# First attention layer: order of the engines' steps, place of the flag check, and row sums divided at the output projection

## What was changed

- ScalarE: the exponentials stand first in the step, for the unit 5 ahead (before: last, 6 ahead); the first two copies of transposed exponentials stand before the counts; moving the output out of PSUM, undivided, is now ScalarE's and stands last.
- TensorE: the flag sum opens the step, for unit 0 (before: closes it, for unit 1); the first two transposes stand before the scores.
- VectorE: the selection is cut in two. `below` (count, and what lies below the threshold) stands first, then `finish` of the unit before, then the rest of `select`, then the statistics. The reciprocals and the output are gone from the step; two semaphores of their own replace uses of `step_done`.
- GpSimd: the first guess stands first, 5 units ahead.
- Output projection: `rsum` of all units is kept, inverted in one instruction, and applied as the rows are gathered, which VectorE does in place of ScalarE.

```diff
...
                     rows = exps[u] if u % TT == 0 else probs[u]
-                    if kb == 0:
-                        pe.wait_ge(kept, ii * UNITS + u + 1)
+                    if kb == 0 and u % TT == 0:
+                        pe.wait_ge(exped, after(ii * UNITS + u + 1))
+                    elif kb == 0:
+                        pe.wait_ge(kept, searched(ii, u) + 1)
                     pe.wait_ge(pT_out[bank], after(c))
                     for j in range(R0):
                         last = nc.tensor.transpose(ps_t[:, bank, j * P:(j + 1) * P],
...
                     .then_inc(unsure_summed, 1)
             def step(has):
-                has(scores, 6)
+                has(sum_unsure, 0)
                 has(turn(0), 0)
                 has(turn(1), 0)
+                has(scores, 6)
                 has(attend(0), 0)
                 has(turn(2), 0)
                 has(attend(1), 0)
                 has(turn(3), 0)
                 has(attend(2), 0)
                 has(attend(3), 0)
-                has(sum_unsure, 1)
             turns(pe, step)
...
                     last = nc.vector.bn_stats(stats[:, slot, j, :], ps_s[:, j, 0:qt * P])
                 last.then_inc(stated, 1)
-            def select(ii, u):
+            def below(ii, u):
                 slot, qt, n = u % SLOTS, u % TT, ii * UNITS + u
                 L = (qt + 1) * P
-                done = [0]
-                def signal(last):
-                    done[0] += 1
-                    last.then_inc(step_done, 1)
-                def settle(last):
-                    signal(last)
-                    dve.wait_ge(step_done, done[0])
                 if qt == 0:
-                    dve.wait_ge(exped, after(n + 1))
-                    nc.vector.reciprocal(rinv[:, slot, :], rsum[:, slot, :]).then_inc(kept, 1)
                     return
-                k = searched(ii, u)
                 dve.sem_clear(step_done)
                 wait_apart(dve, exped, after(n + 1), passed)
-                dve.wait_ge(moved[4], k + 1)
+                dve.wait_ge(moved[4], searched(ii, u) + 1)
                 for j in range(R0):
                     last = nc.vector.tensor_scalar(junk[:, j, 0:L], exps[slot][:, j, 0:L], thr[:, slot, j:j + 1], None,
                                                    ALU.is_ge, ALU.add, accum_out=count[:, slot, 4, j:j + 1])
-                signal(last)
+                last.then_inc(step_done, 1)
...
-                settle(last)
+                last.then_inc(step_done, 1)
+            def select(ii, u):
+                slot, qt, i = u % SLOTS, u % TT, ii * 2 + u // TT
+                L = (qt + 1) * P
+                if qt == 0:
+                    return
+                dve.wait_ge(step_done, 2)
                 nc.vector.tensor_scalar(missing[:], count[:, slot, 4, :], -1.0, float(KEEP), ALU.mult, ALU.add)\
                     .then_inc(step_done, 1)
-                done[0] += 1
                 for j in range(R0):
                     nc.vector.max(top[:, j, 1:TOP + 1], probs[slot][:, j, 0:L])
-                dve.wait_ge(step_done, done[0])
-                last = nc.vector.tensor_tensor(hot[:], iota[:], bcast(missing[:], 2, TOP), ALU.is_equal)
-                settle(last)
+                dve.wait_ge(step_done, 3)
+                nc.vector.tensor_tensor(hot[:], iota[:], bcast(missing[:], 2, TOP), ALU.is_equal).then_inc(step_done, 1)
+                dve.wait_ge(step_done, 4)
                 for side in range(2):
                     last = nc.vector.tensor_tensor(picked[:, :, side, :], hot[:], top[:, :, side:side + TOP], ALU.mult)
-                settle(last)
-                settle(nc.vector.tensor_reduce(bound[:], picked[:], AX.X, ALU.add))
+                last.then_inc(step_done, 1)
+                dve.wait_ge(step_done, 5)
+                nc.vector.tensor_reduce(bound[:], picked[:], AX.X, ALU.add).then_inc(step_done, 1)
+                dve.wait_ge(step_done, 6)
                 nc.vector.scalar_tensor_tensor(out=unsure[:, 0:R0], in0=bound[:, :, 0], scalar=1.0, in1=bound[:, :, 1],
                                                op0=ALU.mult, op1=ALU.is_le,
...
                     row = exps[slot][:, j, 0:L]
                     last = nc.vector.scalar_tensor_tensor(out=probs[slot][:, j, 0:L], in0=row,
                                                           scalar=bound[:, j, 1:2], in1=row, op0=ALU.is_gt,
-                                                          op1=ALU.mult, accum_out=rsum[:, slot, j:j + 1])
-                signal(last)
-                assert done[0] == SELECT_STEPS
...
             def finish(ii, u):
-                slot, qt = u % SLOTS, u % TT
+                slot, qt, i = u % SLOTS, u % TT, ii * 2 + u // TT
                 if qt == 0:
                     return
-                dve.wait_ge(step_done, SELECT_STEPS)
+                wait_apart(dve, selected, searched(ii, u) + 1, passed)
                 wait_apart(dve, unsure_summed, searched(ii, u) + 1, passed)
                 nc.vector.tensor_copy(unsure_int[:], ps_f[0:1, 0:R0 + 1]).then_inc(flagged, 1)
                 wait_apart(dve, flagged, searched(ii, u) + 1, passed)
...
                     with dve.Fori(0, R0) as j:
                         rows_of_head = dve.value_load(unsure_int[0:1, bass.ds(j, 1)])
                         with dve.If(rows_of_head > 0):
-                            select_again(slot, (qt + 1) * P, j)
-                nc.vector.reciprocal(rinv[:, slot, :], rsum[:, slot, :]).then_inc(kept, 1)
-            def output(ii, u):
-                slot, qt, i = u % SLOTS, u % TT, ii * 2 + u // TT
-                bank, c = chunk(ii, u, qt)
-                dve.wait_ge(attended[bank], after(c + 1))
-                dve.wait_ge(kept, ii * UNITS + u + 1)
-                nc.vector.tensor_tensor(o_all[:, i, qt, :].rearrange("p (j d) -> p j d", j=R0),
-                                        ps_o[:, 0:R0 * HD0].rearrange("p (j d) -> p j d", j=R0),
-                                        bcast(rinv[:, slot, :], 2, HD0), ALU.mult).then_inc(scaled, 1)
+                            select_again(i, slot, (qt + 1) * P, j)
+                dve.sem_inc(kept, 1)
             def step(has):
+                has(below, 1)
                 has(finish, 0)
                 has(select, 1)
                 has(statistics, 6)
-                has(output, 0)
-            start_ahead(dve, scaled)
             dve.wait_ge(consts_ready, 6)
             turns(dve, step)
...
                 return stage
             def step(has):
+                has(first_guess, 5)
                 has(move(3), 2)
                 has(move(2), 3)
                 has(move(1), 4)
-                has(first_guess, 6)
                 has(move(0), 5)
             turns(pool, step)
         @block.scalar
         def _(act):
-            start_ahead(act, exped, pT_out)
+            start_ahead(act, exped, pT_out, scaled)
             def exponentials(ii, u):
-                slot, qt, n = u % SLOTS, u % TT, ii * UNITS + u
+                slot, qt, n, i = u % SLOTS, u % TT, ii * UNITS + u, ii * 2 + u // TT
                 L = (qt + 1) * P
                 act.wait_ge(stated, n + 1)
                 for j in range(R0):
-                    sums = {"accum_out": rsum[:, slot, j:j + 1]} if qt == 0 else {}
+                    sums = {"accum_out": rsum[:, i, qt, j:j + 1]} if qt == 0 else {}
                     last = nc.scalar.activation(exps[slot][:, j, 0:L], ps_s[:, j, 0:L], ACT.Exp,
                                                 bias=nmax[:, slot, j:j + 1], **sums)
                 last.then_inc(exped, 1)
...
                     nc.scalar.activation(pT[:, bank, :], ps_t[:, bank, :], ACT.Copy).then_inc(pT_out[bank], 1)
                 return stage
+            def output(ii, u):
+                qt, i = u % TT, ii * 2 + u // TT
+                bank, c = chunk(ii, u, qt)
+                act.wait_ge(attended[bank], after(c + 1))
+                nc.scalar.activation(o_all[:, i, qt, :], ps_o[:, 0:R0 * HD0], ACT.Copy).then_inc(scaled, 1)
             def step(has):
+                has(exponentials, 5)
+                has(probs_out(0), 0)
+                has(probs_out(1), 0)
                 has(count_scores(3), 2)
-                has(probs_out(0), 0)
+                has(probs_out(2), 0)
                 has(count_scores(2), 3)
-                has(probs_out(1), 0)
+                has(probs_out(3), 0)
                 has(count_scores(1), 4)
-                has(probs_out(2), 0)
-                has(probs_out(3), 0)
                 has(count_scores(0), 5)
-                has(exponentials, 6)
+                has(output, 0)
             turns(act, step)
...
+        inverse = m.sbuf("inverse", [P, NB, G0, TT, R0])
+        inverted = m.sem("inverted")
...
-            def gather(b, t):
-                act.wait_ge(turned[t % 2], after(b * 2 + t // 2 - 1))
```

(76 more changed lines are left out.)

## What the kernel has to compute

```python
draft = einsum('bhqd,bhkd->bhqk', qr, kr) + where(qi < ki, neg, 0)
_, draft_indices = top_k(draft, 128)
mask = full(neg); mask[..., draft_indices] = 0; mask = where(qi < ki, neg, mask)
attn = softmax(einsum('bhqd,bhkd->bhqk', qr, kr) / sqrt(16) + mask)
out = einsum('bhqk,bhkd->bhqd', attn, v)
x = layernorm(x + out.reshape(B, Sq, Dm) @ Wo.T)
```

## Baseline

| | us |
|---|---|
| time, median of 3 executions (4107.78 to 4110.86) | 4108.49 |
| profiled execution: its own time | 4110.51 |
| profiled execution: span of the trace | 4108.7 |
| busy in the span: TensorE / VectorE / ScalarE / GpSimd | 3100.0 / 2121.9 / 1864.9 / 1402.0 |

### One profiled run, no edit

One profiled execution on the slowest core, in us unless ns is written; L12 is line 12 of the kernel. 1 busy time (PEld: TensorE's weight loads), 2 busy tenths in 40 slices (PEclk: granted clock), 3 DMA queues, 4 the chain that ended last, 5 costly groups with the idle time before them and its releaser, 6 DMA issues. The chain is left out here.

```text
span 4108.7 us, 51641 instructions
## 1 busy us (share of the span) xinstructions
PE 3100.0 (75%) x14329; PEld 2378.9 (58%) x14329; DVE 2121.9 (52%) x5336; ACT 1864.9 (45%) x4816; POOL 1402.0 (34%) x4637
## 2 busy tenths in 40 slices
PE   7546555465555565456579999989999999999977
PEld 5435454354445555345444444478888888888843
DVE  3366667667766666767672111133344344344345
ACT  3477776577777777577412000032322322322211
POOL 1277666576766666567300000000110110110100
PEclk9855555555555555555569999999999999999988
DMA  5500000000000000000020000010000000000000
GB/s 168 159 16 16 8 16 16 8 16 16 16 16 16 10 14 16 16 8 8 30 83 24 0 0 0 0 47 11 15 26 10 15 26 10 15 26 10 1 25 28
DMA packets 84846, 98.44 MB, mean 24 GB/s; under 512 B 4932, under 2 KB 62664, under 8 KB 82144
## 3 DMA queue, kind: packets, MB, share of 16 engines
q1 hardware_dynamic: 84708, 97.11, 7.4%
HBM read 67.73 MB, written 29.36 MB: 24 GB/s over the span
## 5 line engine op out<-in xcount | busy, mean ns | idle before, releaser
L931 ACT ACTIVATE a_junk_act<-a_exps,a_thr 128x256 bf16<-128x256 f32 (+2 forms) x1536 | 922.5, 608 | 40.1 <-POOL a_thr L894 34.7
L666 PEld LDWEIGHTS a_ps_o<-v_all,a_pT 128*128 128x128 f32 x2560 | 542.6, 316 | 159.6 <-issue 95.8
L666 PE MATMUL a_ps_o<-v_all,a_pT 128*128 (+1 forms) x2560 | 560.4, 363 | 91.0 <-ACT a_pT L944 89.8
L632 PE MATMUL a_ps_s<-a_kT,a_qT 64*128 64x384 f32 (+3 forms) x512 | 118.7, 562 | 574.1 <-ACT a_exps L917 559.9
L1531 POOL TENSOR_TENSOR a_probs<-a_probs,a_rinv 128x1024 f32<-128x1024 f32 x64 | 121.4, 1898 | 1117.6 <-DVE a_rinv L1557 1117.6
L632 PEld LDWEIGHTS a_ps_s<-a_kT,a_qT 64*128 64x128 f32 x512 | 64.1, 308 | 586.8 <-ACT a_exps L917 562.4
L917 ACT ACTIVATE a_exps<-a_ps_s,a_nmax 128x384 f32<-128x384 f32 (+3 forms) x512 | 235.9, 526 | 276.0 <-DVE a_stats L701 258.1
L650 PE MATMUL a_ps_t<-ident_sb,a_probs 128*128 128x128 f32 x1152 | 285.8, 420 | 76.5 <-DVE a_rinv L799 74.9
L1354 PE MATMUL a_ps_p<-a_xT_high,a_w_low 128*128 128x512 f32 (+1 forms) x768 | 316.8, 413 | 6.9 <-DVE a_w_low L1542 6.9
L1357 PE MATMUL a_ps_p<-a_xT_high,a_w_high 128*128 128x512 f32 (+1 forms) x768 | 301.2, 392 | 0.0
L1355 PE MATMUL a_ps_p<-a_xT_low,a_w_high 128*128 128x512 f32 (+1 forms) x768 | 300.6, 391 | 0.0
(11 more groups left out here) (217 smaller groups left out, 6555.5 us busy)
## 6 DMA issues: line engine op xcount, KB each, us to landing
qT_scratch<-p_turned SPq DMA_DIRECT2D x32, 512.0 KB, 3.5
a_qT<-qT_scratch SPq DMA_DIRECT2D x64, 256.0 KB, 2.7
a_loaded<-in_w1T SPq DMA_DIRECT2D x8, 1536.0 KB, 6.4
kT_scratch<-p_turned SPq DMA_DIRECT2D x16, 512.0 KB, 4.7
a_kT<-kT_scratch SPq DMA_DIRECT2D x32, 256.0 KB, 3.5
a_loaded<-in_wo1T SPq DMA_DIRECT2D x8, 1024.0 KB, 4.8
xT_all<-in_qw_gu SPq DMA_DIRECT2D x4, 1376.0 KB, 5.7
p_xT<-in_xT SPq DMA_DIRECT2D x16, 256.0 KB, 2.6
```

Of the source, the lines that this page charges most:

```text
L666: last = nc.tensor.matmul(ps_o[:, j * HD0:(j + 1) * HD0], pT[:, bank, j * P:(j + 1) * P], v_all[:, i, kb, :], start=(kb == 0 and j == 0), ...
L931: last = nc.scalar.activation(junk_act[:, c, j, 0:L], exps[slot][:, j, 0:L], ACT.Sign, bias=thr[:, slot, j:j + 1], scale=-1.0, accum_out=c ...
```

## On the chip

The kernel now needs 2.4% more time.

The changed kernel takes 4206.27 us (median of 4 runs, 4201.45 to 4211.33) against 4108.63 before: 97.6 us slower, ratio 1.0237, 95% interval [1.0219, 1.0255]. The profiled execution took 4211.33 us, its trace spans 4209.5 us.

The account below looks back on a forecast made before the run. No engine was full; waits in the first attention's ring bounded it. ScalarE's 42.4 us plus 11 us waiting gave 53.4 us a pair against 57.0, times 32 pairs 115 us less: 3990 us, between 3915 and 4070.

Parts of the forecast that it names:

- VectorE's wait for the last product: First attention: VectorE's output waits 9.47 us once a pair; moving it off VectorE removes this 9.5 us wait.
- The projection changes by a few us: Output projection: its time was to change by a few us either way.
- Transposes ahead of the scores gain: TensorE, first attention: two transposes put ahead of scores, so most waits of transposes behind scores go; no separate size given.
- ScalarE's work is 42.4 us a pair: First attention: ScalarE's 41.43 us busy plus about 1 us for four short outputs, so about 42.4 us a pair.
- ScalarE will wait some 11 us a pair for transposes: First attention: ScalarE waits some 11 us a pair for transposes, so a pair takes 53.4 us.
- one delay of the check, by the first half: VectorE: the check, and with it the transposes, comes behind the next selection's first half, 5.4 us for 512 keys.
- A pair takes 57.0 us before: First attention before the change: a pair of one sequence and one group takes 56.98 us.
- the forecast gain of 3.6 us a pair: First attention: 53.4 us a pair in place of 57.0, over 32 pairs 115 us less.
- The stated way to a slower kernel: ScalarE's copies wait 5.4 us in three steps of four: 58.6 us a pair, kernel about 4160 us; slower given 0.08.

## Review

### Why the prediction was wrong

The prediction said about 3990 us, faster; the kernel takes 4206. Its steps one by one:

- *VectorE's wait for the last product, 9.5 us in a pair, is the worst link, and moving the output to ScalarE frees it.* Right, and shown: with only the output moved and the row sums divided at the projection, all orders as before, the kernel took 3948.7 us against 4110.2. These 161 us the new orders lost again, and 98 more.
- *The projection changes by a few us.* Right: its start and its end are both 94 us later, so it takes as long as before.
- *Transposes ahead of the scores gain.* Not seen: with the check and the copies put back and the other new orders kept, the kernel took 3942.8 us, with all orders old 3948.7, and the intervals overlap. TensorE's order was not run apart from GpSimd's and from the exponentials' place, so a gain of one and a loss of another could cancel.
- *ScalarE's work is 42.4 us a pair.* Nearly: 41.7 in the trace.
- *ScalarE will wait some 11 us a pair for transposes* (and in the sum, 42.4 + 11 = 53.4 us, for nothing else). This is the step that failed. Short and long pairs alternate in the changed kernel. In a short one of 57.2 us it waited 15.5 us: 14.2 at the copies (5.12, 4.34, 3.12 and 1.14 us, and twice 0.26) and 1.27 for GpSimd's first guess. In a long one of 59.8 us it waited 18.1: 13.9 at the copies and 4.22 for the first guess. The prediction names one delay of the check, by the first half, and no wait of VectorE ahead of that. In the trace VectorE stood 4.73 us before that first half, for the last threshold. The unit's last count had ended by 1017.7 us; GpSimd, at work almost without a pause since 1010.26, made another unit's first guess from 1016.80 to 1021.69 and only then moved the threshold, until 1024.27. That stretch of GpSimd's work had begun when a count ended that stood behind a copy. So the delays come round again, and the prediction counted them once.
- *A pair takes 57.0 us before.* That was one of the long ones; the mean of long and short is 55.3. This term alone made up nearly half of the forecast gain of 3.6 us a pair. One pair is not a period where pairs alternate.
- *The stated way to a slower kernel: the copies wait for the whole first half in three steps of four, a pair takes 58.6 us, the kernel about 4160.* The direction is what happened, and 58.5 us is the measured mean, but that close a match is partly luck. Two copies waited about that long (5.38 and 4.60 us with what follows them); 3.12 and 1.14 us came from later transposes, which TensorE makes behind scores and products; the rest was the wait for the first guess. The 4160 us were too low because they too were counted from 57.0: 32 x (58.5 - 55.3) = 102 us over 4108.6 is 4211, against 4206 measured.

The main cause of the outcome: two of the moves meet, and together they cost 263 us, more than the 161 that the moved output gains. On VectorE the flag check now stands behind the first half of the next selection, so the transposes are released later; on ScalarE the copies of those transposes now stand before the counts, so ScalarE waits for the check with counts queued behind. The counts feed the threshold, the threshold starts the next first half, and that holds the next check: check, transposes, copies, counts, threshold, first half, check. Undoing either move weakens the ring. With the check alone put before the first half the kernel took 4016.3 us; with ScalarE's copies alone put back between the counts, 4024.9; with both, 3942.8. So either move alone costs 73 to 82 us, and their meeting another 108. ScalarE's idle time before counts, copies, exponentials and outputs together follows the times: 628 us in the changed kernel, 435, 451 and 367 in those three. The part before copies alone (519.2 us, then 214.4, 239.5 and 72.0) does not: it was 206.4 us in a kernel that took 4236.0, where ScalarE stood before its counts instead.

That ScalarE could not go on with other work is visible: the threshold for the count that followed the two copies was written by 1027.12 us (GpSimd's instruction of 0.50 us at 1026.62), yet ScalarE, which had idled since 1025.84, began it at 1032.31, behind the copies. The Trainium skill, page "PSUM — Partial Sum Buffer", section "Engine vs sequencer instructions", states that the queues of ScalarE, VectorE and GpSimd are strict FIFO. The trace agrees: from 1027.12 us until the copy began at 1030.96, 3.8 us, the count was ready and ScalarE idle.

The strongest rival was GpSimd: its first guess, 4.9 us long, now stands before the last move of the threshold, for which VectorE waits 4.73 us. With the two swapped back the kernel took 4236.0 us, 30 more: VectorE waited less (157.1 us in all against 273.5), ScalarE 441.2 us for the first guess instead of 86.6. And with the first guess left first but the check and the copies put back, the kernel took 3942.8 us. The wait was real, a link of the ring, but the first guess standing first does not make the loss by itself.

Still open: how much GpSimd's and TensorE's new orders add while both moves are in, since neither was put back whole in the changed kernel; and why two pairs of a turn differ by 2 to 3 us in the kernels before and changed and by about 1 us with both moves undone. In the changed kernel the difference lies in ScalarE's wait for the first guess (1.27 and 4.22 us); no run was made for it.

### What to carry to other kernels

When several in-order engines pass work round in steps, judge a reorder by the ring it closes, not by the wait it removes: a stage moved forward on the consumer (here the copies, 73 us) and a stage moved back on its producer (the check, 82 us) can cost more together than apart (263 us). Do not put an instruction that waits for another engine ahead of ready work whose result that other engine needs for its next step. Follow two whole periods for every engine with the durations of the trace, thresholds and small GpSimd chains included; here such a schedule, made after the result, gave 56.8 us a pair where the trace's short ones have 57.2, and it put the orders that gain under the kernel before and those that lose over it, while the prediction's count, which names no wait for GpSimd, had the sign wrong. It is no substitute for a run: for the first guess one place later it gave 0.6 us a pair less, and the pairs grew by 0.5 to 1.6.
